# Rings of 14 tiles, gelu's result kept in PSUM, and all five tap products summed on TensorE

## The diff under test

Rings and loop bodies hold 14 tiles (loads in the room of both `xa` buffers), and 14 tiles may be loaded early. All rows of the last clip are sent before the first scatter. Gelu writes its result back over its input in PSUM, where both steps of `split` read it; ScalarE instead of VectorE copies the transposed tile, and `up` waits for `split` of the tile two before. In the first part the tap weights and the tokens' inverse deviations are written to PSUM (`ps_k`, `ps_y2`), the two additions of products on VectorE are left out, and TensorE sums all five products. Rounds of `pixels` and `tokens` share a ring of three PSUM banks.

```diff
-UN = 8
+UN = 14
+IN0 = 9
+TURNED = 7
...
-EARLY = 2 * UN
+EARLY = UN
...
+PASS = {4: 0, 3: 1, 0: 2, 1: 3, 2: 4}
...
-        xg = [a.rearrange("p (s w) -> p s w", s=SUB) for a in cells(xa_all[0], 0, SUB * ROW, UN)]
-        hf = cells(pr, 0, FC * MT, 2)
-        hhi = [a.bitcast(F16) for a in cells(pr, 2 * FC * MT, FC * MT // 2, 2)]
-        hlo = [a.bitcast(F16) for a in cells(pr, 3 * FC * MT, FC * MT // 2, 2)]
-        xT = [a.bitcast(F16) for a in cells(pr, 4 * FC * MT, MT, 4)]
-        ysb = [a.rearrange("p (s c) -> p s c", s=SUB) for a in cells(pr, 5 * FC * MT, SUB * C, UN)]
+        xg = [a.rearrange("p (s w) -> p s w", s=SUB) for a in (
+            cells(xa_all[0], 0, SUB * ROW, IN0) + cells(xa_all[1], 0, SUB * ROW, UN - IN0))]
+        hhi = [a.bitcast(F16) for a in cells(pr, 0, FC * MT // 2, 2)]
+        hlo = [a.bitcast(F16) for a in cells(pr, FC * MT, FC * MT // 2, 2)]
+        xT = [a.bitcast(F16) for a in cells(pr, 2 * FC * MT, MT, TURNED)]
+        ysb = [a.rearrange("p (s c) -> p s c", s=SUB) for a in cells(pr, 2 * FC * MT + TURNED * MT, SUB * C, UN)]
...
+        RING = (0, 1, 6)
+        ps_a = [ps[0:P1, i, 0:3 * (HK + C)] for i in RING]
         ps_b = [ps[:, 2 + i, 0:PIECE] for i in range(4)]
-        ps_x = [ps[0:P2, 6 + i, 0:2 * (C + E)] for i in range(2)]
-        ps_r = ps[0:P2, 6, 2 * (C + E):2 * (C + E) + HIST * E]
-        ps_w = ps[:, 7, 2 * (C + E):2 * (C + E) + 2]
+        ps_x = [ps[0:P2, i, 0:2 * (C + E)] for i in RING]
+        ps_k = ps[0:P1, 7, 0:J1 * HK].rearrange("p (j k) -> p j k", k=HK)
+        ps_r = ps[0:P2, 7, J1 * HK:J1 * HK + HIST * E]
+        ps_y2 = ps[0:P2, 7, J1 * HK + HIST * E:J1 * HK + HIST * E + J2]
+        ps_w = ps[:, 7, 500:502]
+        A_ROUNDS, C_ROUNDS = [(0, NA), (NA, 2 * NA)], []
+        for n in range(CLIPS):
+            at = max(A_ROUNDS[-1][1], C_ROUNDS[-1][1] if C_ROUNDS else 0)
+            C_ROUNDS.append((at, at + len(CR[n])))
+            if n + 2 < CLIPS:
+                A_ROUNDS.append((at + NC, at + NC + NA))
...
-            lead, per = 10, 3
-            i = 0
-            for k, (q, j) in enumerate([(q, j) for q in range(2) for j in range(J2)]):
-                if j == 0:
-                    choice(CLIPS - 1, q)
-                if k >= lead and (k - lead) % per == 0:
-                    combine(i, i)
-                    i += 1
-                dispatch(1, j, q)
-            for r in range(i, UN):
+            clip(CLIPS - 1, 1)
+            for r in range(UN):
...
+            def keep_turned(i, r):
+                act.wait_ge(s_T, i + 1)
+                nc.scalar.copy(xT[r % TURNED], ps_t[r % 2]).then_inc(s_xTc, 1)
+
             def gelu(i, k):
                 act.wait_ge(s_F1, i + 1)
-                nc.scalar.activation(hf[k].rearrange("p (u f) -> p u f", u=2), ps_h[k], ACT.Gelu,
-                                     scale=zscale[:, 0:1]).then_inc(s_gelu, 1)
-
+                nc.scalar.activation(ps_h[k], ps_h[k], ACT.Gelu, scale=zscale[:, 0:1]).then_inc(s_gelu, 1)
+
+            keep_turned(0, 0)
             for i in range(2):
+                keep_turned(i + 1, i + 1)
                 gelu(i, i)
             with act.Fori(0, ITERS) as it:
                 for r in range(UN):
                     i = it * UN + r
-                    act.wait_ge(s_split, i + 1)
+                    keep_turned(i + AHEAD, r + AHEAD)
                     gelu(i + 2, r % 2)
...
-                    last = (j < 2 and k == 4) or (2 <= j < 4 and k == 3) or k == 2
+                    last = (k, j) in ((3, 3), (2, 7), (2, 11), (2, 15))
                     ins = nc.tensor.matmul(ps_b[j // 4][:, (j % 4) * P1:(j % 4 + 1) * P1], P[k][:, g, :], ident[0:P1, 0:P1],
-                                           start=False, stop=(last and j % 4 == 3))
-                    if last and j % 4 == 3:
+                                           start=False, stop=last)
...
+            sum_taps(0, 0, 0, TAPG[0])
+            sum_taps(0, 1, 0, TAPG[1])
             sum_taps(0, 2, 0, TAPG[2])
...
                 if n + 1 < CLIPS:
                     sum_taps(n + 1, 3, 7, TAPG[3])
+                    sum_taps(n + 1, 0, 0, TAPG[0])
                     if n + 2 < CLIPS:
                         pixels(n + 2, 3, NA)
+                    sum_taps(n + 1, 1, 0, TAPG[1])
                     sum_taps(n + 1, 2, 0, TAPG[2])
...
-                    pe.wait_ge(s_gelu, i + 1)
+                    pe.wait_ge(s_split, i + 1)
                     up(i + 2, r + 2, w[r + 2])
                     down(i, r, w[r])
...
-                    eh = ex[:, :, h * TAPS:(h + 1) * TAPS]
-                    did(TT(eh, eh, taps_rstd, ALU.mult))
+                    taps = slice(h * TAPS, (h + 1) * TAPS)
+                    did(TT(ps_k[:, :, taps], ex[:, :, taps], taps_rstd, ALU.mult))
...
-                by = ex[:, shift:, :].rearrange("p j (h k) -> p j h k", k=TAPS)[:, :, :, k:k + 1]
+                by = ps_k[:, shift:, :].rearrange("p j (h k) -> p j h k", k=TAPS)[:, :, :, k:k + 1]
...
-                for k, freed in ((4, 1), (3, 2)):
+                for k in (4, 3, 0, 1):
                     if n:
-                        dve.wait_ge(s_b, 4 * (n - 1) + freed)
+                        dve.wait_ge(s_b, 4 * n)
                     product(n, k).then_inc(s_pr, 1)
-                for k in (0, 1):
-                    did(product(n, k))
-                settle()
-                did(TT(P[1][:, 2:], P[1][:, 2:], P[0], ALU.add))
 
             def last_products(n):
 
-                if n:
-                    dve.wait_ge(s_b, 4 * n)
-                did(product(n, 2))
-                settle()
-                TT(P[2][:, 2:], P[2][:, 2:], P[1], ALU.add).then_inc(s_pr, 1)
+                product(n, 2).then_inc(s_pr, 1)
...
-                rsqrt(cut(var2[b]), cut(y2), cut(u2), LN_T_EPS)
-                yb2 = cut(y2).rearrange("p (j o) -> p j o", o=1)
+                dve.wait_ge(s_rdk, C_ROUNDS[n][1])
+                rsqrt(cut(var2[b]), cut(y2), cut(u2), LN_T_EPS, cut(ps_y2))
+                yb2 = cut(ps_y2).rearrange("p (j o) -> p j o", o=1)
...
-            def keep_turned(i, r):
-                dve.wait_ge(s_T, i + 1)
-                nc.vector.tensor_copy(xT[r % 4], ps_t[r % 2]).then_inc(s_xTc, 1)
-
             def split(i, k):
                 dve.wait_ge(s_gelu, i + 1)
-                TS(hhi[k], hf[k], hscale[:, 0:1], None, ALU.mult).then_inc(s_hh, 1)
+                hi, lo = (a[k].rearrange("p (u f) -> p u f", u=2) for a in (hhi, hlo))
+                TS(hi, ps_h[k], hscale[:, 0:1], None, ALU.mult).then_inc(s_hh, 1)
                 dve.wait_ge(s_hh, i + 1)
-                STT(out=hlo[k], in0=hf[k], scalar=hscale[:, 0:1], in1=hhi[k],
+                STT(out=lo, in0=ps_h[k], scalar=hscale[:, 0:1], in1=hi,
                     op0=ALU.mult, op1=ALU.subtract).then_inc(s_split, 1)
 
-            for i in range(AHEAD):
-                if i == 2:
-                    late_table()
-                keep_turned(i, i)
+            late_table()
             split(0, 0)
             with dve.Fori(0, ITERS) as it:
                 for r in range(UN):
                     i = it * UN + r
                     dve.wait_ge(s_F2, i + 2)
                     split(i + 1, (r + 1) % 2)
-                    dve.wait_ge(s_F1, i + 1)
-                    keep_turned(i + AHEAD, r + AHEAD)
```

More of the change, by code:

```diff
@@ L203, in metaformer @@
         ps = ctx.enter_context(nc.psum_tensor("ps", [C, 8, 512], F32))
-        ps_a = [ps[0:P1, i, 0:3 * (HK + C)] for i in range(2)]
+        RING = (0, 1, 6)
+        ps_a = [ps[0:P1, i, 0:3 * (HK + C)] for i in RING]
         ps_b = [ps[:, 2 + i, 0:PIECE] for i in range(4)]
-        ps_x = [ps[0:P2, 6 + i, 0:2 * (C + E)] for i in range(2)]
-        ps_r = ps[0:P2, 6, 2 * (C + E):2 * (C + E) + HIST * E]
-        ps_w = ps[:, 7, 2 * (C + E):2 * (C + E) + 2]
+        ps_x = [ps[0:P2, i, 0:2 * (C + E)] for i in RING]
[9 more added lines that the diff above has]
+                A_ROUNDS.append((at + NC, at + NC + NA))
         ps_t = [ps[:, 5 * k, 0:MT].bitcast(F16) for k in range(2)]
@@ L221, in metaformer @@
         s_pgo, s_tgo = sem("pool_goes"), sem("transposes_go")
-        s_a, s_ak, s_av = sem("pixels_centred"), sem("pixels_kept"), sem("pixel_variance")
+        s_rd, s_rdk, s_av = sem("round_centred"), sem("round_kept"), sem("pixel_variance")
         s_lgs, s_exp = sem("taps_shifted"), sem("taps_exp")
         s_pr, s_b, s_x1 = sem("products"), sem("taps_summed"), sem("x1")
-        s_cx, s_xt, s_sq2 = sem("tokens_centred"), sem("tokens_kept"), sem("token_variance")
+        s_sq2 = sem("token_variance")
         s_xh, s_hi, s_lo, s_rowc = sem("tokens_normed"), sem("hi_rows"), sem("lo_rows"), sem("rows_copied")
@@ L255, in _ @@
             sp.wait_ge(s_tab, 2)
-            sp.wait_ge(s_pr, 3 * (CLIPS - 1))
+            sp.wait_ge(s_pr, TAPS * (CLIPS - 1))
             for b in range(2):
@@ L259, in _ @@
             for r in range(UN):
+                if r == IN0:
```

(71 more changed lines are left out.)

## The computation

```python
# 1: each pixel's channels normed, then five causal taps over the frames of its clip
w_logits = einsum('tbc,oc->tbo', xt, W_weight).reshape(T, B, 4, 5)
weights = softmax(w_logits, axis=-1)
out = einsum('tbhrk,tbhk->tbhr', win, weights)      # five earlier frames
x = x + out
# 2: tokens of 128 channels (6272), normed; top 2 of 8 experts
w, idx = top_k(softmax(xf @ Wr), 2)
h = gelu(xf @ w1, approximate=False)                # 128 -> 512
acc = acc + g[:, None] * (h @ w2)                   # 512 -> 128
t = t + acc
```

## The kernel as it stood

| | us |
|---|---|
| median time | 418.0 |
| profiled execution, its own time | 418.51 |
| its span | 416.6 |
| TensorE busy | 296.1 (71%) |
| VectorE busy | 293.9 (71%) |
| ScalarE busy | 189.9 (46%) |
| GpSimd busy | 253.9 (61%) |

### Profiler output for the unedited kernel

One profiled execution on the slowest core, in us unless ns is written; L12 is line 12 of the kernel. 1 busy time (PEld: TensorE's weight loads), 2 busy tenths in 40 slices (PEclk: granted clock), 3 DMA queues, 4 the chain that ended last, 5 costly groups with the idle time before them and its releaser, 6 DMA issues.

```text
span 416.6 us, 9459 instructions
## 1 busy us (share of the span) xinstructions
PE 296.1 (71%) x2960; PEld 271.4 (65%) x2961; DVE 293.9 (71%) x555; ACT 189.9 (46%) x471; POOL 253.9 (61%) x228
## 2 busy tenths in 40 slices
PE   3759977786683550378346399999999999995262
PEld 3649966676673440268235398998989899894151
DVE  0298799999899939898142448787878878784293
ACT  2993365363444653246032236565655656563000
POOL 5000003787787877877777777777777777777000
PEclk9965597596595585599698979999999999999565
DMA  8950000111111151133221223333233222320898
GB/s 264 350 150 1 0 2 13 39 46 46 47 38 46 41 148 38 38 91 105 65 71 57 76 83 96 90 88 90 83 85 89 84 78 85 83 82 1 299 390 237
DMA packets 38916, 39.70 MB, mean 95 GB/s; under 512 B 6048, under 2 KB 31906, under 8 KB 38896
## 3 DMA queue, kind: packets, MB, share of 16 engines
q1 hardware_dynamic: 28624, 21.77, 18.4%
q0 software_dynamic: 7040, 13.10, 9.4%
q10 hardware_dynamic: 3232, 4.59, 3.5%
HBM read 22.08 MB, written 18.27 MB: 97 GB/s over the span
## 4 chain that ended last, share of the span: by engine, by line
PE 40%; DVE 27%; issue 10%; POOL 8%; ACT 5%; DMA 5%; SPq 1%; POOLq 1%; ACTq 0%; DVEq 0%
DVE pr L722 6%; PE ps L524 6%; PE ps L602 5%; PE ps L617 5%; PE ps L618 5%; PE ps L616 5%; PE ps L603 5%; PE ps L604 5%; POOL slot_rows L314 4%; POOL expert_rows L340 4%; PE ps L591 3%; ACT junk L388 2%; DMA w1hi<-expert_rows 2%; DVE xh L761 2%; SPq L289 1%
## 5 line engine op out<-in xcount | busy, mean ns | idle before, releaser
L314 POOL DMA_INDIRECT slot_rows<-rows,idx x98 | 122.9, 1254 | 91.2 <-DVE idx L812 61.7
L340 POOL DMA_INDIRECT expert_rows<-pr,xa x112 | 124.8, 1115 | 38.2 <-issue 32.9
L467 ACT ACTIVATE pr<-ps,zscale 128x1024 f32<-128x1024 f32 x58 | 64.6, 1113 | 96.8 <-PE ps L604 96.8
L616 PE MATMUL ps<-w2hi,pr 128*128 x448 | 79.4, 221 | 0.0
L617 PE MATMUL ps<-w2lo,pr 128*128 x448 | 79.3, 221 | 0.0
L618 PE MATMUL ps<-w2hi,pr 128*128 x448 | 79.3, 221 | 0.0
L916 DVE TENSOR_SCALAR pr<-pr,hscale 128x1024 f16<-128x1024 f32 x57 | 42.9, 753 | 46.9 <-PE ps L618 46.9
L918 DVE SCALAR_TENSOR_TENSOR pr<-pr,hscale 128x1024 f16<-128x1024 f32 x57 | 73.2, 1284 | 2.0
L602 PE MATMUL ps<-pr,w1hi 128*128 128x256 f16 x232 | 65.7, 283 | 0.2 <-DVE pr L912 0.2
L524 PE MATMUL ps<-ident,pr 98*128 98x98 f32 x336 | 59.4, 358 | 8.8 <-DVE pr L743 8.8
L603 PE MATMUL ps<-pr,w1hi 128*128 128x256 f16 x232 | 65.5, 283 | 0.0
(11 more groups left out here) (141 smaller groups left out, 415.8 us busy)
## 6 DMA issues: line engine op xcount, KB each, us to landing
xa<-slot_rows SPq DMA_DIRECT2D x59, 130.0 KB, 2.2
big<-expert_rows SPq DMA_DIRECT2D x9, 448.0 KB, 7.4
x_all<-in_x SPq DMA_DIRECT2D x3, 784.0 KB, 14.2
big<-in_L_ffn_W ACTq DMA_DIRECT2D x1, 2048.0 KB, 13.0
out<-x_all SPq DMA_DIRECT2D x4, 490.0 KB, 7.0
expert_rows<-pr,xa POOLq DMA_INDIRECT x112, 2.3
slot_rows<-rows,idx POOLq DMA_INDIRECT x98
out<-x_all SPq DMA_DIRECT2D x3, 392.0 KB, 9.1
```

The lines of the kernel that those rows point to most:

```text
L314: nc.gpsimd.indirect_dma_start(slot_dram, bass.IndirectOffsetOnAxis(idx[b][:, j, q:q + 1], 0), rows[b][:, j, q, :], None).then_inc(s_sc[b] ...
L340: nc.gpsimd.indirect_dma_start(y_dram, bass.IndirectOffsetOnAxis(xg[r][:, u, C:C + 1].bitcast(U32), 0), ysb[r][:, u, :], None, bounds_chec ...
L467: nc.scalar.activation(hf[k].rearrange("p (u f) -> p u f", u=2), ps_h[k], ACT.Gelu, scale=zscale[:, 0:1]).then_inc(s_gelu, 1)
L616: nc.tensor.matmul(dst, hh, hi[c], start=(c == 0), stop=False)
```

## Forecast, written ahead of the run

The prediction took GpSimd, which issues all indirect transfers with almost no slack, to bound the kernel. From 418 us it took 14 (scatters), 9 (sends) and 3 (loop turns), and added 7 (extra sums): 399 us, between 390 and 412.

## On the chip

Faster: a run takes 2.7% less time than it did.

| kernel | median us | ratio to before (95% interval) |
|---|---|---|
| before | 418.25 | |
| changed | 406.93 (405.31 to 408.2, 4 runs) | 0.9727 (0.9680 to 0.9774) |

The change saves 11.3 us. The profiled execution of the changed kernel took 405.92 us, with a span of 404.1 us against 416.6 us before.

The account below looks back on a forecast made before the run.

Parts of the forecast that it names:

- shorter instructions of GpSimd: GpSimd's scatters in the tile stage and its sends of token rows get shorter: 14 us and 9 us off.
- GpSimd is held up by VectorE's reads from SBUF, 14 us: Tile stage: with gelu's result in PSUM a scatter pair takes about 2.6 us, not 2.88; 56 tiles times 0.25 us.
- GpSimd's start, plus the sum of its instructions, plus a tail: Whole kernel: the end is GpSimd's start (about 67 us), plus 98 sends and 112 scatters, plus about 33 us.
- these 9 us of my sum: First part: 98 sends gain some 0.1 us each, as products read weights from PSUM; 8 to 10 us.
- the extra sums, 7 us: First clip: TensorE sums 60 instead of 42 products a clip; 36 more records cost 7.8 us, perhaps 6, before GpSimd's start.
- later clips hidden under GpSimd's backlog: First part: the extra sums of later clips lie partly under GpSimd's backlog, since VectorE loses two additions each.
- three loop turns fewer save 3 us: Tile loop: GpSimd waits 1.3 us once in eight tiles, so three turns fewer save about 3 us.
- only reorders GpSimd's work: Last clip's sends: no longer interleaving scatters with them merely reorders GpSimd's work; no term in the sum.
- VectorE and ScalarE hold their new work: Tile stage: VectorE's first split grows from 0.75 to about 1.2 us, ScalarE takes the copy; both fit in 2.88 us.
- the longer run would raise the clock: First clip's sums on TensorE: the added records cost perhaps 6 us instead of 7.8 if the clock rises.

## Review

### Why the prediction was right in direction and range, and too high in the gain

I forecast 399 us (390 to 412); it is 406.9 us, from 418.25 us. The gain is 11.3 us, not 19. That it fell in the range is in part luck: the sum took 23 us off for shorter instructions of GpSimd, which put back one at a time were worth 4.4 and 0.7 us, and it had no term for TensorE's stops while the last rows are sent.

**The main cause.** The gain comes from the tile stage, where TensorE no longer stops while the last clip's rows are sent: its stops in the tile stage fell from 31.6 to 9.3 us, and that stage became 24.1 us shorter. The gain stays small because a steady tile takes TensorE 2.87 us before and after, and because the first part as a whole gives nothing. With the change in the tile stage alone the kernel took 402.8 us, with that in the first part alone 418.2 us, beside 417.5 us for the kernel before in the same round. The two edits of the first part work against each other: on top of the changed tile stage, weights in PSUM bring 6.8 us (402.8 to 396.0 us), and the extra sums on TensorE cost 10.9 us (396.0 to 406.9 us). In the tile stage two things do it together: gelu's result in PSUM shortens GpSimd's pair of scatters from 2.88 to 2.56 us, and rings of 14 tiles with all sends ahead of the scatters keep TensorE at work, so that between 200 and 240 us it is busy for 35.7 us instead of 18.6 us (28.9 us with rings of 8 and the old order alone put back). With gelu's result back in SBUF alone the kernel took 411.3 us, with rings of 8 and the old order alone 412.1 us; with both, and the copy of the transposed tile back on VectorE, the 418.2 us above. The tile stage became 24.1 us shorter; it also begins 11.8 us later, because TensorE sums 60 instead of 42 products a clip.

**Right as a mechanism, too large as a term: GpSimd is held up by VectorE's reads from SBUF, 14 us.** I read 0.3 us of each pair of scatters so, and took 56 of them off the time. Busy time of the scatters fell by 15.9 us, and with gelu's result alone put back to SBUF pairs took 2.88 us again. The Trainium skill says it in its page "GPSIMD Engine Reference", section "Key points": GpSimd shares its SBUF interfaces with VectorE, and meets contention with instructions "in a 2-port perf mode or with two SBUF inputs". The trace agrees: the first step of the split, one input, went from 0.75 us (SBUF) to 1.28 us (PSUM), and the second, with two inputs in SBUF before and one now, kept its 1.28 us, while the scatters lost their delay. Which of the two steps held GpSimd up was not tried apart, and the trace doesn't tell: in the kernel before a scatter of 1.25 us began at 291.15 us, inside the first step (290.79 to 291.54 us), and ran on beside the second. In the first part a send beside VectorE's products took 2.95 us before; beside the four products at 91 to 98 us of the changed kernel every send took 0.96 us, and with the weights alone back in SBUF one took 2.65 us again. The term was still too large: with gelu's result alone back in SBUF the kernel took 4.4 us more (411.3 us) and not 14, since TensorE needs its 2.87 us a tile however short the pairs are.

**Wrong, and the step that failed: "GpSimd's start, plus the sum of its instructions, plus a tail" stays the end.** It fitted the kernel before, but only because two engines were level there: in its steady stretch GpSimd took 2.88 us for a pair of scatters and TensorE 2.87 us for a tile. I added up the gains of GpSimd (14 us, 9 us) as if it would stay without slack. It shortened by more than I said, 36.8 us in all, its sends of token rows by 20.9 us instead of 9. But it then waited 5.3 and 6.3 us for the row numbers of two clips, and 6.8 us for TensorE, and kept TensorE's 2.87 us a tile to the end. TensorE had taken over. With the tap weights alone back in SBUF sends grew by 13 us and the time by 0.7 us, within the uncertainty: in this kernel these 9 us of my sum can't be told from nothing. They are worth 6.8 us where the extra sums are gone.

**Mis-sized: the extra sums, 7 us, with later clips hidden under GpSimd's backlog.** With 18 products more a clip for TensorE to sum, the sums of the first clip grew by 7.7 us (18.2 to 25.9 us), as forecast, and GpSimd started 7.1 us later. But the later clips counted too. The backlog went away with the shorter sends, and it had never covered TensorE: before, the chain of waits up to the tile stage holds no send. In the second and third clip the chain of the changed kernel has 30 records of sums after the ranks where 14 were, 6.2 and 6.6 us in place of 2.1 and 3.2. The tile stage began 11.8 us later. With VectorE's two additions of products alone put back the kernel took 396.0 us, so the term is 10.9 us.

**Wrong: three loop turns fewer save 3 us.** GpSimd waited 1.3 us once in eight tiles, and I took each turn saved for a gain. But the longer loop has dearer turns. TensorE lost 0.77 to 0.82 us at each of the last five turns of the loop of 8 in the kernel before, and 4.26, 0.97 and 4.08 us at the three turns of the loop of 14.

**Wrong: the order of the last sends "only reorders GpSimd's work".** TensorE hangs on what GpSimd delivers: with the old order and rings of 8 alone put back TensorE stopped for 11.1 us between 205 and 240 us, where the changed kernel loses 4.3 us to a loop turn, and the kernel took 5.2 us more. Order and rings were put back together, so how much is the order's own is not shown.

**Right: VectorE and ScalarE hold their new work.** The first step of the split takes 1.28 us (I said 1.2), the copy of the transposed tile on ScalarE 0.59 us, and tiles still pass at 2.87 us.

### What to carry to other kernels

Before adding up gains of the engine that is full, look at the next one: how much of the gain can it follow? Here GpSimd gave 36.8 us and the end moved 11.3 us, because TensorE needed its 2.87 us a tile before and after, and had itself been given more work in the first part. Giving an idle engine another engine's work is free only where it is idle on the path, and stays so: put each half of such a change alone on the chip, as here one half was worth 14.7 us, the other nothing, and one edit of it (the extra sums) cost 10.9 us. The best kernel of this record is the changed one without that edit, at 396.0 us.

When one operand of VectorE can lie in PSUM at a cost that VectorE can bear, GpSimd's transfers beside it get shorter. Here the products took 1750 ns with both operands in SBUF and 1747 ns with one in PSUM, but the first step of the split went from 753 to 1283 ns. And this pays only if GpSimd then doesn't wait for what VectorE and TensorE deliver.

### What the runs showed of the hardware

TensorE's sums of the first clip ran from 28 to 52 us without a gap (24.00 us busy of 24.00), and the granted clock was 0.50 throughout, the 1.2 GHz level. So each added record cost its full 0.215 us (25.86 us by 120). I had hoped that the longer run would raise the clock.

The clock of the same code differs between runs. Between 40 and 78 us the granted clock was 0.68 in the changed kernel, and 0.76 in the kernel with gelu's result in SBUF, whose first part is the same:

```profile
40.00:78.00 38.00, 36.07 (x244) 35.26 (x244) 22.10 (x52) 15.15 (x71) 2.31 (x3) 0.76 0.01 3
```

Its tile stage began at 180.5 us and not at 185.3 us. Where TensorE is on the path of the first part, this may be part of the spread of the runs; what makes the clock differ is not known.

The three turns of the loop of 14 tiles cost TensorE 4.26, 0.97 and 4.08 us. After the last the granted clock was 0.50 from 325.6 to 330.2 us, and matmuls of 256 columns followed each other every 0.21 us instead of 0.11 us; then it was 1.00 again. Why two turns are dear and one is cheap was not found.
